# SyncE's order at a phase boundary and around the reciprocals, in a fused two-attention kernel

**Profile.** The page is one execution under the profiler, slowest core; times in us unless marked ns, Lnnn a source line. Parts: engine busy times, 40 slices in busy tenths (PEclk is TensorE's granted clock), DMA queues, the critical chain, the costliest instruction groups (busy, mean ns, idle before and its releaser), DMA issues.

```text
span 1552.8 us, 61746 instructions
## 1 busy us (share of the span) xinstructions
PE 1490.3 (96%) x27114; PEld 748.1 (48%) x27114; DVE 1186.0 (76%) x1207; ACT 1118.4 (72%) x2219; POOL 446.3 (29%) x930
## 2 busy tenths in 40 slices
PE   6999999999999999999999999999999999999994
PEld 4567777754444444444444444444444444444431
DVE  7767776688877878878788787787877878878782
ACT  3366666667777777777788776787778877777682
POOL 5321111533323322333223331333223322330110
PEclk9899999999999999999999999999999999999997
DMA  7131111334232232322323222232232232321202
GB/s 240 43 100 45 47 46 40 134 100 145 74 102 96 86 106 72 118 88 75 107 82 117 94 72 85 100 107 93 74 102 97 91 99 73 117 87 55 70 25 63
DMA packets 116078, 138.48 MB, mean 89 GB/s; under 512 B 14946, under 2 KB 90467, under 8 KB 115683
## 3 DMA queue, kind: packets, MB, share of 16 engines
q1 hardware_dynamic: 115810, 134.54, 26.8%
HBM read 65.04 MB, written 62.39 MB: 82 GB/s over the span
## 4 chain that ended last, share of the span: by engine, by line
PE 84%; DMA 5%; ACT 3%; issue 2%; DVE 2%; SPq 2%; POOL 1%; ACTq 0%; DVEq 0%; POOLq 0%
PE s L948 52%; PE cps L1039 24%; PE misc L948 7%; DMA ks<-dram_qk_b 4%; ACT probs L729 3%; SPq L407 1%; SPq L484 1%; PE misc L943 1%; DMA ctx_b<-dram_raw_b 0%; DVE fin L812 0%; DMA ks<-dram_qk_a 0%; POOL parts L553 0%; PE misc L1182 0%; DVE stats L793 0%; POOL xtok L612 0%
## 5 line engine op out<-in xcount | busy, mean ns | idle before, releaser
L905 DVE TENSOR_REDUCE neg_max<-s 128x1 f32<-128x1024 f32 (+7 forms) x1024 | 1122.0, 1106 | 324.9 <-PE s L948 281.3
L729 ACT ACTIVATE probs<-s 128x512 f32<-128x512 f32 x1792 | 975.3, 598 | 317.6 <-PE s L948 312.8
L948 PE MATMUL s<-qs,ks 99*32 99x512 bf16 (+2 forms) x7680 | 683.9, 373 | 2.6
L948 PE MATMUL s<-ks,qs 96*32 96x512 bf16 (+3 forms) x7680 | 604.7, 370 | 12.3 <-DMA ks<-dram_qk_b 9.5
L1039 PE MATMUL cps<-probs,vs 128*32 128x256 f32 (+1 forms) x7296 | 596.5, 375 | 0.3 <-ACT probs L729 0.3
L948 PEld LDWEIGHTS s<-qs,ks 99*32 99x32 bf16 x7680 | 225.5, 94 | 383.3 <-ACT probs L729 267.5
L1039 PEld LDWEIGHTS cps<-probs,vs 128*32 128x32 f32 x7296 | 245.2, 109 | 172.4 <-ACT probs L729 0.8
L948 PEld LDWEIGHTS s<-ks,qs 96*32 96x32 bf16 x7680 | 221.1, 97 | 111.3 <-DMA ks<-dram_qk_b 13.1
L585 POOL TENSOR_TENSOR mparts<-neg_max,zeros 128x8 bf16<-128x8 f32 x128 | 26.0, 203 | 856.7 <-DVE neg_max L905 856.4
L948 PE MATMUL s<-mask_k,ident_h 128*32 128x128 bf16 x1024 | 100.7, 220 | 0.0
L651 POOL TENSOR_TENSOR parts<-full,zeros 128x512 bf16<-128x512 f32 x48 | 61.4, 1280 | 77.6 <-ACT full L760 77.6
(11 more groups left out here) (122 smaller groups left out, 605.2 us busy)
## 6 DMA issues: line engine op xcount, KB each, us to landing
dram_qk_b<-parts SPq DMA_DIRECT2D x48, 384.0 KB, 3.3
qs<-dram_qk_b SPq DMA_DIRECT2D x96, 192.0 KB
ks<-dram_qk_b SPq DMA_DIRECT2D x96, 192.0 KB
dram_qk_b<-parts SPq DMA_DIRECT2D x48, 256.0 KB, 3.1
dram_raw_b<-csb SPq DMA_DIRECT2D x96, 128.0 KB, 4.4
dram_qk_b<-parts SPq DMA_DIRECT2D x48, 128.0 KB, 3.4
vsrc<-srcT SPq DMA_DIRECT2D x12, 512.0 KB, 3.4
ctx_b<-dram_raw_b SPq DMA_DIRECT2D x48, 128.0 KB
```

What stands on the lines that cost most here:

```text
L729: nc.scalar.activation(buf[:, lo:hi], s2[bank][:, 0:hi - lo], ACT.Exp, scale=scale).then_inc(exp_done, 1)
L905: last = ve.tensor_reduce(neg_max[k % 2][:, t:t + 1], s1[n % 2][:, lo:hi], AX.X, ALU.max, negate=True)
L948: last = te.matmul(dst[c0:c0 + STRIP, :], lhsT[:, c0:c0 + STRIP], rhs, start=start, stop=stop, tile_position=(0, c0))
```

**Old kernel.**

- median of 3 runs: 1558.84 us (1556.27 to 1561.48)
- the profiled execution: 1554.55 us, its span 1552.8 us
- TensorE matmuls busy: 1490.3 us, 96%
- VectorE busy: 1186.0 us, 76%
- ScalarE busy: 1118.4 us, 72%
- GpSimd busy: 446.3 us, 29%
- DMA queue of the transfers: 26.8% of 16 engines' span
- mean granted TensorE clock: 0.987
- chain that ended last: PE 84%, DMA 5%, ACT 3%, issue 2%, DVE 2%, SPq 2%

**Reference program.**

```python
xn = layernorm(x)
# A: 16 heads of 8, rotary, causal
q, k, v = split(xn @ qkv_w.T + qkv_b); q, k = rope(q), rope(k)
A = softmax(causal(q @ k.T / sqrt(8))) @ v @ out_w.T + out_b
# B: node c takes its q, k, v from earlier nodes
nodes = {-1: xn}
for c in range(6):
    nsrc = min(c + 1, 5); snode = c - nsrc
    q = ew[c,0] * (nodes[c-1] @ We[eq] + be[eq])
    k = ew[c,1] * (nodes[snode] @ We[ek] + be[ek])
    v = ew[c,2] * (nodes[snode + nsrc//2] @ We[ev] + be[ev])
    o = softmax((q @ Wq) @ (k @ Wk).T / sqrt(16)) @ (v @ Wv) @ Wo     # 8 heads
    nodes[c] = act_w[c] * o + q
out = x + A + layernorm(nodes[5]) * ln_g + ln_b
```

**Modification.** In every phase but A0, BE and T, the load of the next phase's first unit is issued at step 7 ahead of the store of `mrows`, where it was issued behind it. In the phases of B, the store of the reciprocals is issued ahead of the load of the next unit and of the raw context's store in its step (step 4 of B0, step 3 of BL and BE), where it was issued behind both. VectorE takes the reciprocals of BL and BE at step 2, turn 7, where it took them at step 3, turn 0. The tail is as it was.

```diff
@@ SyncE, phase, for k in range(STEPS[kind]) @@
                     u = UP * ph + k
+                    if kind != "T" and k == SPREAD_AT.get(kind):
+                        spread_reciprocals(kind, r, b)
                     if k < UP - 1 and kind != "T":
                         load_unit(kind, r, k + 1, b)
                     if kind_at(kind, k, 3):
...
                         read_before(kind, r, b, READ_AT[kind][k], "sums")
-                    if k == SPREAD_AT.get(kind):
+                    if kind == "T" and k == SPREAD_AT[kind]:
                         spread_reciprocals(kind, r, b)
+                    if k == UP - 1 and kind not in ("A0", "BE", "T"):
+                        load_unit(kind, r, UP, b)
                     if kind_at(kind, k, 1):
 
                         sp.wait_ge(mrow_sb, u)
...
                                     [(parts_done, 4 * g + 1), (parts_done, 4 * g + 3), (parts_done, 4 * g + 4)])
-                    if k == UP - 1 and kind not in ("BE", "T"):
+                    if k == UP - 1 and kind == "A0":
                         load_unit(kind, r, UP, b)
@@ VectorE, phase @@
-                        if NORMS.per[kind] and (k, i) == ((2, 7) if kind == "T" else (SPREAD_AT[kind], 0)):
+                        if NORMS.per[kind] and (k, i) == ((2, 7) if kind in ("BL", "BE", "T") else (SPREAD_AT[kind], 0)):
                             dve.wait_ge(sums_in, 16 * NORMS.after(kind, r))
```

**After the run.** The edit saved 1.8% of the run time.

| | before | changed |
|---|---|---|
| median | 1557.55 us (1553.93 to 1561.48, 4 runs) | 1529.32 us (1528.82 to 1532.03, 4 runs) |
| ratio | | 0.9817, 95% interval 0.9801 to 0.9834 |
| profiled execution | 1554.55 us, span 1552.8 | 1529.78 us, span 1528.0 |
| PE busy | 1490.3 us | 1485.7 us |
| granted TensorE clock | 0.987 | 0.986 |

The change makes the kernel 28.2 us faster. The forecast was 21 us (1538 us, range 1530 to 1549), so the direction and both mechanisms held, and the size missed, just past the lower end of the range. "Span" is the time from the first to the last instruction of a profiled execution.

A forecast was written before the change was run, and what follows sets the result against it. TensorE was taken to bound the kernel in the phases of B; its gaps of 9.5 and 12.1 us sum to 21.6 us, nearly all expected as gain, so 1558.8 - 21 gives about 1538 us, range 1530 to 1549.

The forecast's parts named there:

- both mechanisms: Phases of B: earlier key load removes TensorE's boundary waits, 9.5 us; earlier reciprocals' store removes its waits for contexts, 12.1 us.
- the wait at the boundary: TensorE waits for the keys of the next phase's first unit, twelve times, 9.5 us in all; should be gone.
- the "issue" wait: TensorE's ten gaps before the next node's product, 12.1 us in all, taken as waits for GpSimd's normalized contexts.
- one end time: GpSimd's multiplication ends at 658.35 in the profile, and TensorE needs its result at that point.
- the product by about as much: GpSimd idled 3.10 us before its multiplication, so it can follow the store's 2.7 us, against waits of 2.3 us at most.
- microseconds to spare: What moves behind the reciprocals on SyncE, 0.4 us for the load, has this much slack.
- the fear of late sums: Sums land after step 2, turn 7; VectorE, then SyncE's load wait: 1.3 us in 11 phases, about 1573 us; slower 0.03.
- 9.5 + 12.1 = 21.6 us: TensorE's gaps at the next phase's keys plus those before the node's product; nearly all expected as gain.

**Why the change is worth 28 us, and why the forecast said 21.**

**Main cause, shown.** TensorE sets the pace in the attention phases of B, and it stopped twice in most phases: at the start of a phase for its first keys, and in step 4 for the normalized contexts of the last node. Both waits hung on when SyncE issued a transfer. Issued earlier, both are gone: the profiled span fell from 1552.8 to 1528.0 us, the ten steps with the node's product from 169.9 to 154.1 us, and the twelve boundaries from 142.5 to 131.2 us. With the earlier load alone the kernel took 1550.0 us, with the earlier reciprocals alone 1544.0 us, beside 1564.2 us for the kernel before in that session. The medians fell by 28.2 us in the first session and by 36.2 us in the last: the changed kernel took 1529.3 and 1530.0 us, the kernel before 1557.6 and 1566.2.

**Right: the load of the next phase's first keys can go out about 4.5 us sooner, and the wait at the boundary vanishes.** It went out 1.2 us behind the raw context's store instead of 5.6 us, 4.4 us sooner. In B nothing was delayed by it: the rows of maxima, now behind it, were still issued 0.03 us after they were ready. In A they went out about 0.3 us later, and no wait of a matmul came of it.

**Right: the "issue" wait is a wait for GpSimd's product of contexts and reciprocals.** The forecast inferred this from one end time. Now it holds in ten of ten phases of three kernels that TensorE starts 0.10 us behind the product's end: in the kernel before, with the load alone moved, and with two more operations of GpSimd put ahead of the product, which brought the wait back (16.2 us) after the change had removed it.

**Right: the reciprocals' store 2.7 us sooner, the product by about as much.** Measured from the same step's transposition, the store moved by 2.7 us on average and the product's start by 3.2 us. The product now ends 1.3 to 2.2 us before TensorE starts on it (its lead); in a second trace of the changed kernel the lead was 0.11 us in one phase, 0.41 in another, and no wait came of it. What moved behind the store on SyncE was to have microseconds to spare. That held but for two steps, in B0 and in one BL phase, which took 0.9 us more together.

**Right: VectorE's earlier turn costs nothing, and the fear of late sums was empty.** The forecast's strongest counter-case had the sums late and 1573 us. The sums' read is issued 8.9 us ahead of the step's transposition, the sums have landed 6.2 to 7.1 us ahead of it, and the reciprocals are taken 4.6 us ahead of it, at the end of the turn's last maximum with no wait. With the turn put back the kernel took 1532.0 us, against 1530.0 for the full change in another session, which the intervals do not tell apart, and the ten steps took 154.5 us instead of 154.1. So the turn buys next to no time. Whether it buys lead is not shown: the product led by 1.9 and 1.4 us on average in two traces of the changed kernel, and by 1.2 us in the one trace without the turn.

**Wrong: the size, by reading idle time as lost time.** The sum was 9.5 + 12.1 = 21.6 us, the idle time of TensorE's matmul row at the two waits. The same execution lost 27.2 us there by the lengths of its steps, each taken from one transposition of the maxima on TensorE to the next (one in every step) and compared with the same step of the changed kernel: 15.8 us for 12.1 idle at the product, 11.4 for 9.5 at the boundaries. The missing 5.6 us have two parts.

The first, some 4.0 us, is how the rows are drawn. A group of eight matmuls is shown as 0.61 us long, but in the steady stream the next group begins 0.43 us after the start of this one. Idle time counts from the end of the 0.61, so each stop hides 0.18 us, 4.0 us over 22 stops. The Trainium skill ("Perfetto Trace Analysis", Tensor Engine Instruction) says that the profiler estimates a matmul's end from the size of the instruction and does not observe it. The rows here overlap (0.61 long, 0.43 apart), which fits that, and no run separates a wrong end from matmuls that really overlap.

The second, 1.6 us, is TensorE's clock. In nine of the ten steps with the product the loss is 0.2 to 0.4 us more than the idle time; in the tenth it is 1.75 us more. That step has the longest stop of the trace, 2.28 us, and 0.8 us after TensorE resumed, its granted clock (the clock that the chip lets it run at) fell from its upper level (2.4 GHz) to its lower (1.2 GHz) for 3.4 us. These are the stretches before, during and after, the clock third from the end of each row, and the matmuls:

```profile
951.00:957.40 6.40, 4.13 (x77) 1.73 (x70) 4.55 (x4) 3.59 (x8) 2.34 (x1) 1.00 0.48 139
958.20:961.60 3.40, 3.40 (x28) 1.52 (x24) 0.00 (x0) 0.74 (x2) 0.00 (x0) 0.50 0.00 0
961.70:968.00 6.30, 6.30 (x104) 3.33 (x96) 3.92 (x4) 4.25 (x9) 0.37 (x2) 1.00 0.01 3
```

```profile
957.41 1.22 PE L948 MATMUL misc<-ctx_b,cur 128*32 128x512 f32 x8 [2.28 <-issue]
958.33 2.01 PE L948 MATMUL misc<-srcT,cur 128*32 128x512 f32 x8
```

The second of these rows takes 1.07 us in another phase (at 659.30). The other traces bear this out. Each of the four with the waits for the product (two of the kernel before, the load alone moved, the product delayed) has one such fall between 70 us and the tail. It begins within 1.2 us of the end of the trace's longest stop of that kind (2.12 to 3.41 us), and in each that step lost 1.74 to 1.83 us more than its idle time. The four without these waits (two of the changed kernel, the reciprocals alone moved, VectorE's turn put back) have none. So with its stops the change also removed a loss of clock, which the forecast put at nothing. That the stop brings the fall is read from this coincidence, four of four against none of four.

With 27.2 for 21.6 the forecast's own sum would have been 1531.6 us, inside the range.

**Wrong: a fast execution's waits set against a median.** The waits came from a trace of 1554.55 us and were subtracted from a median of 1558.84 us, as if they were the same in both. They need not be: in a second trace of the kernel before, of 1561.73 us, the matmuls' idle time at the product was 16.3 us instead of 12.1, and the two kinds of steps took 5.0 us more, while the steps without a wait took the same (1142.7 and 1142.8 us). By the lengths of the steps the two waits cost 32.2 us there, against 27.2. A wait on a late transfer varies with that transfer, and once it is hidden most of the variation goes as well: the changed kernel's eight timed runs lie between 1528.8 and 1532.0 us, the kernel before's first four between 1553.9 and 1561.5. So a median can hold more of such a wait than a fast trace shows, and the range should have reached further down. That the median executions of the first session held more of it is inferred, not traced. What stays open is the base itself: the kernel before had medians of 1557.6, 1564.2 and 1566.2 us in three sessions, and no trace of one of its slowest executions was taken. Their mean granted clock was lower (0.982 at 1570.8 us, 0.986 at 1559.2), so more falls of the clock behind longer stops may be a part of it; that is not shown.

**What to carry to other kernels.**

Where one engine sets the pace, compare the starts of a landmark that returns in every step, step by step: a stop shows as the excess over the same step without a stop, and that excess, not the idle row, is what its removal is worth. It also holds what the clock lost behind the stop. "issue" in front of an instruction can be a wait for a product whose end lies just before it: look which operand ended 0.1 us earlier. In a queue that one engine issues in program order, put what a later stage waits for ahead of what only has to be ready within the step, and leave room in the range for the variation of the hidden wait.

**What the runs showed of the hardware.**

TensorE's granted clock fell to its lower level in the middle of the kernel once in each of the four traces with waits for the product, for 3.4 us, at the end of stops of 2.12, 2.28, 2.95 and 3.41 us. Each time that step lost about 1.6 us more than the other steps with such a stop did beyond their idle time. Other stops of 2.05 to 2.81 us in the same traces were not followed by a fall.

The store of the reciprocals moves 32 KB and took SyncE 0.4 us to issue in the kernel before, but it landed 4.1 to 5.5 us after the issue. In nine of the changed kernel's ten BL phases it still landed after 4.1 to 5.0 us, though it now has no loads ahead of it in its step; going first made it start sooner and hardly land faster. The read of it, broadcast to 512 KB, let the waiting GpSimd start 6.5 to 7.0 us after the read's issue in the kernel before. The Trainium skill ("Perfetto Trace Analysis", DMA Instruction — HWDGE) says that the profiled span of such an instruction leaves out the data's movement, and that the final semaphore write waits for the data's write to be confirmed, which can take long when it goes to HBM. The 0.4 us beside 4 to 5 us agree with the first; no run here separates out the second.
